# A conv, attention and expert tower: the delta rule without its queries on VectorE, and one stage per batch behind it

## The chip, the cores and the metric

One core of one Trainium2 chip runs the whole program in one launch. The metric is device time in microseconds (us) of that launch, as the median of several runs. The kernel before takes 2154.2 us.

## What is computed

The reference is a two-layer tower on an input of 8 batches, 64 channels and 750 positions. The width is 128, in 8 heads of 16. Everything is float32. Layer 0 is a convolution, an attention and a mixture of experts, and no line of it differs in the change. Layer 1 is a delta-rule attention followed by hashed routing to 64 experts:

```
q, k, v, beta = heads(x@Wq), heads(x@Wk), heads(x@Wv), sigmoid(heads(x@Wb))
q, k = q / norm(q), k / norm(k)
def step(S, (qt, kt, vt, bt)):                   # one S of 16x16 per batch and head
    pred = einsum('bhk,bhkv->bhv', kt, S)
    S = S + einsum('bhk,bhv->bhkv', kt, bt * (vt - pred))
    return S, einsum('bhk,bhkv->bhv', qt, S)     # the output of this position
y = layernorm(scan(step)) @ Wo
...
expert = floor(8 * (layernorm(h) @ W_hash.T)) mod 64     # 2 per token
# a token beyond an expert's capacity is dropped; then gelu(x @ W1[e] + b1[e]) @ W2[e] + b2[e]
```

## The kernel before

The program is a row of stages. Each is a function with a block of its own, all engines meet at a barrier between two of them, and inside a block semaphores alone set the order. The stages that matter here, in order:

**`delta_projections`** (L952). For each batch TensorE makes k, q, v and beta, ScalarE and VectorE normalise k and q, TensorE turns them so that features lie on partitions, ScalarE copies them to `turned` (L1060), and `kept` (L1103) on VectorE copies them once more into `kq_all`, where the 75 chunks of 10 positions come first. The rows of k also go to DRAM.

**`triangular_coefficients`** (L1151). For each batch, GpSimd multiplies k with itself shifted by 1 to 9 positions within each chunk (L1192), TensorE sums over the features of a head (L1206), and VectorE turns the sums into three 5x5 matrices per chunk: it scales (L1253, L1261), copies (L1274), does a forward substitution (L1279, L1283) and multiplies by beta (L1288). ScalarE copies one matrix (L1225), and a DMA of 2812.5 KB stores the batch in DRAM from one buffer.

**`delta_rule`** (L1307). The sequential part: 75 chunks, all 8 batches side by side, in two streams x = 0 and 1 of 4 batches each. A stream's step on a chunk runs in a ring over three engines:

- TensorE, `residuals` (L1433): state times the chunk's 10 keys and 10 queries, 16 matmuls of 32x32 by 20 columns, each in two passes (float32).
- VectorE: eight operations (L1524 to L1541) solve the 10x10 triangular system and end with the 32x32 transpose L1541 that gives `u_rows`. GpSimd has made the part with v ahead (L1391) and keeps the result (L1403).
- TensorE, `add_updates` (L1445): k times u into the state in PSUM.
- ScalarE, `new_state` (L1485): four masked copies of the state to SBUF. `keep_q` (L1475) copies the products with the queries to `o_all`.

ScalarE's program order in chunk c is `new_state(c-1, 1)`, `keep_q(c, 0)`, `new_state(c, 0)`, `keep_q(c, 1)`. Nothing on VectorE waits for a `keep_q`.

**`within_chunks`** (L1548) adds the part of the outputs that comes from positions of the same chunk: products on GpSimd, sums over heads on TensorE, a multiplication (L1609) and an addition (L1618) on VectorE. **`delta_output`** (L1623) turns the outputs, takes layernorm moments (L1708), projects by Wo (L1669) and adds the residual (L1730). A small layernorm stage follows.

**`route`** (L1750) normalises, scores and ranks the tokens in three groups of 16 tiles, and scatters them by 96 indirect DMAs of GpSimd (L1811). At its start SyncE issues the loads of the first 8 experts' weights and of all biases, so they land while the routing runs. **`experts`** (L1943) loads the tokens of 8 experts (L1973) and runs the 64 experts; ScalarE waits there for `biases` before its first instruction, and then for the weights.

## Time and profile before

| | us |
|---|---|
| median of 3 runs (2152.34 to 2157.66) | 2154.2 |
| the profiled execution: its own time | 2156.07 |
| its span, first to last instruction | 2154.2 |
| `delta_projections` | 110.8 |
| `triangular_coefficients` | 193.0 |
| `delta_rule` | 370.6 |
| `within_chunks` | 142.5 |
| `delta_output`, the layernorm stage and `route` | 259.1 |
| `experts` | 247.0 |

The stages are cut at their barriers, and the rest of the span lies ahead of them or in the final `combine`. PE is TensorE, PEld its weight loads, DVE is VectorE, ACT ScalarE, POOL GpSimd, SP SyncE. In a timeline row `x4` means that four instructions in a row were merged, and the brackets give the idle time ahead and what ended it. PEclk is the granted clock of TensorE as a share of 2.4 GHz.

### The profile page before, as it was taken

Reading aid. Unit: us, or ns where it says so; the run is one execution under the profiler, and the core shown is the slowest. Engines: PE = TensorE matmul, PEld = TensorE weight load, DVE = VectorE, ACT = ScalarE, POOL = GpSimd, SP = SyncE. Lnnn points to the kernel's source line nnn. Section 1 sums busy time; section 2 is a strip of 40 time slices with the busy share of each in tenths; the row PEclk is TensorE's granted clock in tenths of the full one; section 3 lists DMA queues with packets and bytes.
Section 4 is the critical chain, followed back from the end, with each engine's and each line's share of the span. In section 5 each row is a group of like instructions: output and inputs, shape, how many; then the busy total and the mean of one; then the engine's idle time right before and its main releaser. Section 6 shows DMA issues by size and latency. Waiting matters only on the chain. (4 is left out here: it accounts for less than half of the span.)

```text
span 2154.2 us, 55288 instructions
## 1 busy us (share of the span) xinstructions
PE 1355.2 (63%) x16900; PEld 900.4 (42%) x16900; DVE 1137.9 (53%) x3426; ACT 850.1 (39%) x2171; POOL 537.0 (25%) x647
## 2 busy tenths in 40 slices
PE   8553899999994677643425555556665500199991
PEld 4332333333333455422224444443325500199991
DVE  1487122222224137689957888887986840033333
ACT  1233788888882014400013333331002200177770
POOL 0023000000001000043312222226640187555551
PEclk9766899999996558777655555556776555599996
DMA  3023422222215101122332222220000411166756
GB/s 68 4 86 101 56 44 43 43 43 43 43 21 219 53 5 29 29 107 107 147 107 79 71 66 77 77 77 1 0 1 0 166 43 42 48 199 208 209 166 180
DMA packets 148753, 167.28 MB, mean 78 GB/s; under 512 B 44552, under 2 KB 125526, under 8 KB 146775
## 3 DMA queue, kind: packets, MB, share of 16 engines
q1 hardware_dynamic: 128958, 133.90, 23.1%
q0 software_dynamic: 13504, 26.54, 3.8%
q10 hardware_dynamic: 6232, 6.14, 1.1%
q8 instruction: 27, 0.44, 0.1%
q14 instruction: 32, 0.25, 0.0%
HBM read 101.60 MB, written 66.53 MB: 78 GB/s over the span
## 5 line engine op out<-in xcount | busy, mean ns | idle before, releaser
L668 ACT ACTIVATE att_e<-tower_banks,att_guard 125x750 f32<-125x750 f32 x384 | 339.5, 886 | 72.9 <-PE tower_banks L565 68.7
L565 PE MATMUL tower_banks<-att_piece_b,att_piece_a 96*125 96x375 bf16 x768 | 201.6, 349 | 26.2 <-DMA att_piece_b<-head_pieces 9.9
L1485 ACT ACTIVATE delta_state<-tower_banks,delta_masks 128x32 f32<-128x32 f32 x596 | 123.2, 289 | 220.4 <-PE tower_banks L1445 220.4
L590 PE MATMUL tower_banks<-att_e,att_values 125*32 125x187 f32 (+2 forms) x2816 | 196.6, 352 | 14.9 <-DVEq L733 14.7
L1433 PE MATMUL tower_banks<-delta_kq,delta_state 32*32 32x20 f32 x4800 | 106.1, 219 | 83.4 <-ACT delta_state L1485 80.7
L1994 POOL DMA_INDIRECT result_rows<-experts_y,experts_index x128 | 127.8, 999 | 118.9 <-DVE experts_y L2117 95.0
L1192 POOL TENSOR_TENSOR coef_products<-delta_values_kq_all 128x675 f32 (+8 forms) x72 | 68.9, 975 | 332.5 <-PEq L1200 230.3
L1445 PE MATMUL tower_banks<-delta_u_rows,delta_k_rows 10*32 10x32 f32 x4800 | 98.9, 238 | 80.3 <-DVE delta_u_rows L1541 47.7
L729 DVE COPY att_values<-attention_values_n 125x64 f32 (+1 forms) x96 | 18.8, 196 | 240.9 <-ACT att_e L668 218.3
L1206 PE MATMUL tower_banks<-coef_products,tower_block_sum 128*128 128x504 f32 (+5 forms) x192 | 72.7, 532 | 102.5 <-DVEq L1265 87.7
L565 PEld LDWEIGHTS tower_banks<-att_piece_b,att_piece_a 96*125 96x125 bf16 x768 | 81.0, 138 | 128.7 <-ACT att_e L668 100.0
L2064 ACT ACTIVATE experts_w_chunks<-routing_w 128x512 f32<-128x512 f32 x64 | 72.0, 1126 | 158.5 <-DMA experts_x<-slot_rows 158.5
L1433 PEld LDWEIGHTS tower_banks<-delta_kq,delta_state 32*32 32x32 f32 x4800 | 91.3, 146 | 101.3 <-issue 99.6
L1811 POOL DMA_INDIRECT slot_rows<-route_rows,route_slot_in x96 | 116.4, 1212 | 63.5 <-issue 34.5
L2072 ACT ACTIVATE experts_inner<-tower_banks,routing_b 128x240 f32<-128x240 f32 x256 | 105.5, 462 | 47.5 <-PE tower_banks L2027 47.4
L1586 PE MATMUL tower_banks<-within_products,tower_block_sum 128*128 128x510 f32 (+6 forms) x224 | 97.3, 560 | 40.5 <-DVEq L1614 36.7
L2035 PE MATMUL tower_banks<-routing_w,experts_inner 128*120 128x128 f32 x1024 | 122.3, 273 | 0.0
L1445 PEld LDWEIGHTS tower_banks<-delta_u_rows,delta_k_rows 10*32 10x32 f32 x4800 | 82.6, 148 | 93.2 <-issue 92.8
L817 POOL MEMSET expert_of_batch_zeros<- 128x2580 f32 x1 | 2.3, 2252 | 469.4 <-POOLq L63 469.4
L2027 PE MATMUL tower_banks<-experts_xT,experts_w_chunks 128*128 128x240 f32 x512 | 117.8, 374 | 1.3 <-DVE experts_xT L2109 1.3
L2035 PEld LDWEIGHTS tower_banks<-routing_w,experts_inner 128*120 128x120 f32 x1024 | 116.4, 183 | 0.0
L2015 PE MATMUL tower_banks<-tower_ident,experts_x 120*128 120x120 f32 x128 | 24.5, 273 | 130.5 <-DMA experts_x<-slot_rows 130.5
(245 smaller groups left out, 2695.8 us busy)
## 6 DMA issues: line engine op xcount, KB each, us to landing
routing_w<-moe_w SPq DMA_DIRECT2D x128, 256.0 KB
chunk_coefficients<-coef_out SPq DMA_DIRECT2D x8, 2812.5 KB
delta_coef<-chunk_coefficients SPq DMA_DIRECT2D x25, 900.0 KB
head_pieces<-heads_pieces SPq DMA_DIRECT2D x8, 1125.0 KB
att_piece_a<-head_pieces SPq DMA_DIRECT2D x96, 93.8 KB
att_piece_b<-head_pieces SPq DMA_DIRECT2D x96, 93.8 KB
slot_rows<-expert_of_batch_zeros POOLq DMA_DIRECT2D x6, 1290.0 KB
experts_x<-slot_rows SPq DMA_DIRECT2D x64, 120.9 KB
```

The lines of the kernel that those rows point to most:

```text
L565: mm = nc.tensor.matmul(psum[2 * (q % 2) + half][0:TT, 0:HALF], piece_a[:, g, q, j * TT:(j + 1) * TT], piece_b[:, g, q, half * HALF:(half ...
L590: mm = nc.tensor.matmul(psum[4 + half][32 * q:32 * q + 32, lo:hi], values[0:TT, s % EBUFS, q, :, :].rearrange("p a f -> p (a f)"), e[0:TT, ...
L668: nc.scalar.activation(e[0:TT, s % EBUFS, q, :].rearrange("p (a t) -> p a t", a=2), psum_banks[0:TT, 2 * (q % 2):2 * (q % 2) + 2, 0:HALF], ...
L1433: mm = nc.tensor.matmul(psum[2 * x + bank][rows, 2 * C * b:2 * C * (b + 1)], state[rows, b, :], kq[rows, u, b, :], start=True, stop=True)
L1445: mm = nc.tensor.matmul(state_bank(x, part)[32 * w:32 * w + 32, 32 * at:32 * at + 32], k_rows[rows, u, b, :], u_rows[rows, u, b, :], start ...
L1485: ins = nc.scalar.activation(state[:, lo:lo + BS // 2, F * head:F * head + F], state_bank(x, part).rearrange("p (b k) -> p b k", k=32)[:, ...
L1586: nc.tensor.matmul(psum[n % BANKS][:, 0:(hi - lo) * width], block_sum[:], products[:, d % BUFS, lo * width:hi * width], start=True, stop=T ...
L1811: nc.gpsimd.indirect_dma_start(slots_dram, bass.IndirectOffsetOnAxis(slot_in[0:TT, a, t:t + 1], 0), rows[0:TT, a, t, :], None, bounds_chec ...
L1994: nc.gpsimd.indirect_dma_start(pairs_dram, bass.IndirectOffsetOnAxis(index[0:HP, u, k:k + 1], 0), y[0:HP, u, k, :], None, bounds_check=B * ...
L2027: nc.tensor.matmul(psum[j][:, 0:SLOTS], w1_chunks[:, u % 2, j, :], xT[:, u % 2, :], start=True, stop=True).then_inc(s["inner_psum"], 1)
L2035: mm = nc.tensor.matmul(psum[6 + u % 2][0:HP, k * D:(k + 1) * D], inner[:, u % 2, j, k * HP:(k + 1) * HP], w2[:, u, j, :], start=(j == 0), ...
L2072: nc.scalar.activation(inner[:, u % 2, j, :], psum[j][:, 0:SLOTS], ACT.Gelu, bias=b1[:, bass.ds(e, 1), j:j + 1].rearrange("p o j -> p (o j ...
```

## The change

**Projections.** ScalarE writes k and minus q straight into `k_all` and `q_all`, laid out [batch, position]. The copies `kept` on VectorE are gone.

**Coefficients.** VectorE writes the negated products into `inv` itself, with no copy. The cross matrix is made by ScalarE from PSUM, 12 operations per batch, and ScalarE now frees the PSUM banks. The final multiplication is done row by row on the lower triangle. `out` has two buffers, which ScalarE sets to zero at the start (5625 elements per partition each).

**Delta rule.** The residual matmuls have the 10 keys alone. Four identity matmuls per stream put v into PSUM ahead of them. VectorE's step has seven operations. The second half of the residual reaches `coupling` by a ScalarE copy, `keep_rest`, which stands where `keep_q` stood. The fourth of VectorE's seven operations, the reduction to `w_x`, waits for it. Every sixth chunk ScalarE also copies the whole state to `snaps`.

**`finish`** takes the place of `within_chunks`, `delta_output`, the layernorm stage and `route`. It is written out without loops, 10 turns of 7 slots g. In a turn, batch b gets its outputs by attention over tiles of 60 positions: TensorE forms the dots of k and q (L1664), VectorE masks them (L1885), TensorE adds the part from the snapshots (L1679) and weighs u with the masked dots (L1691). Batch b-1 gets its moments, projection, residual and normalisation, and batch b-2 its routing and 12 scatters, all in the same turn.

**Experts.** The first loads of weights and biases stand in `experts`, behind its barrier.

```diff
 def kq_turned(b, which):                         # projections, ScalarE
-    nc.scalar.activation(turned[:, which, half * HALF:(half + 1) * HALF], psum[base + half][:, 0:HALF], ACT.Identity)
+    nc.scalar.activation((q_all if which else k_all)[:, bass.ds(b, 1), half * HALF:(half + 1) * HALF],
+                         psum[base + half][:, 0:HALF], ACT.Identity, scale=-1.0 if which else 1.0)
 ...
 # triangular_coefficients, ScalarE
+def body(b, u):
+    for n, (d, width, lo, hi) in enumerate(groups):
+        if n < NEG:
+            act.wait_ge(s["neg_ready"], 2 * (NEG * b + n + 1))
+        else:
+            act.wait_ge(s["dots_psum"], NG * b + n + 1)
+        nc.scalar.activation(out[:, u, lo:hi, at:at + (s1 - s0 - 1) * (SUB + 1) + 1:SUB + 1],
+                             dots[:, :, s0:s1], ACT.Identity, scale=-1.0).then_inc(s["cross_ready"], 1)
+        act.wait_ge(s["cross_ready"], NG * b + n + 1)
+        act.sem_inc(s["dots_free"], 1)
 ...
 def residuals(c, u, x, bank):                    # delta_rule, TensorE
-    pe.wait_ge(q_taken[x], c + 1)
+    pass_gate(pe, rest_kept[x], c + 1, gate)
+    for w in range(4):
+        nc.tensor.matmul(psum[2 * x + bank][rows, C * BS * x:C * BS * (x + 1)].rearrange("p (b t) -> p b t", t=C),
+                         ident[rows, rows], kv[rows, u, own(x), C:2 * C], start=True, stop=False, skip_group_check=True)
 ...
 # delta_rule, ScalarE
-def keep_q(c, x, bank):
-    pass_gate(act, r_taken[x], c + 1, act_gate)
+def keep_rest(c, x, bank):
+    pass_gate(act, first_made[x], c + 1, act_gate)
+    nc.scalar.activation(coupling[:, x, :, :, SUB], psum[2 * x + bank]...[:, :, SUB:C],
+                         ACT.Identity).then_inc(rest_kept[x], 1)
 def body(c, u, first, turn, half, uses, bank, tile):
     if not first:
         new_state(c - 1, 1)
+    if tile is not None:
+        nc.scalar.activation(snaps[...], state[...], ACT.Identity).then_inc(snap_kept, 1)
-    keep_q(c, 0, bank)
+    keep_rest(c, 0, bank)
     new_state(c, 0)
-    keep_q(c, 1, bank)
+    keep_rest(c, 1, bank)
 ...
 # delta_rule, VectorE, one stream
-first_terms[.., 0:SUB] = inv1 * k_s[.., 0:SUB]
-terms[.., SUB] = v_all + k_s[.., SUB:C]
-u_pad[.., 0:SUB] = reduce(first_terms)           # 10 wide, v's part by GpSimd
+nc.vector.tensor_tensor(p_x, inv1, along(r_1), ALU.mult).then_inc(first_made[x], 1)
+chain.link(nc.vector.tensor_reduce(u_pad[:, u, b, 0:SUB], p_x, AX.X, ALU.add))
 chain.link(nc.vector.tensor_tensor(terms[:, :, :, 0:SUB], cross, along(u_pad[:, u, b, 0:SUB]), ALU.mult))
+dve.wait_ge(rest_kept[x], c + 1 + 2)
 chain.link(nc.vector.tensor_reduce(w_x, terms, AX.X, ALU.add))
 chain.link(nc.vector.tensor_tensor(p_x, inv2, along(w_x), ALU.mult))
 chain.link(nc.vector.tensor_reduce(u_pad[:, u, b, SUB:C], p_x, AX.X, ALU.add))
 nc.vector.transpose(u_rows..., u_pad...).then_inc(u_ready[x], 1)
 ...
 # finish, TensorE
+for turn in range(B + 2):
+    b, p, pp = turn, turn - 1, turn - 2
+    for g in range(NG):                          # NG = 7
+        if now:
+            from_state(b, g + 1); dots(b, g + 1) # dots(b + 1, 0) at the last g
+            weigh(b, g)                          # waits for masked(b, g)
+        # g: 0 o_turned(p, 0), x_turned(pp, 1); 1 o_turned(p, 1), scores(pp); 2, 3 projected(p, 0 and 1);
+        #    4 ranks(pp), u_turned(b + 1, 0); 5 u_turned(b + 1, 1); 6 x_turned(p, 0)
+# finish, ScalarE, one turn: o_kept(p), x_kept(pp, 1), masked_queries(b + 1), root(p, 0), u_kept(b + 1, 0),
+#    root(p, 1), u_kept(b + 1, 1), second_rows(p), x_kept(p, 0)
 ...
 # experts, SyncE
 for u in range(U):
     load_x(u, u)
+    load_weights(sp, io, weights, u, u)
+    if u == 0:
+        sp.dma_start(b1[:], io["moe1_b1"]).then_inc(biases, 16)
+        sp.dma_start(b2[:], io["moe1_b2"].partition_broadcast(128)).then_inc(biases, 16)
```

How the instructions stand now, at three places. First ScalarE in the loop of `delta_rule`, a chunk and a half: the kernel before,

```order
L1475 ACTIVATE delta_values_o_all<-tower_banks 128x40
L1482 ISA
L1485 ACTIVATE delta_state<-tower_banks,delta_masks 128x2x16 x2
L1482 REGISTER_ALU
L1485 ACTIVATE delta_state<-tower_banks,delta_masks 128x2x16 x2
L1475 ISA
L1475 ACTIVATE delta_values_o_all<-tower_banks 128x40
```

and the change, where the copy into `delta_coupling` is `keep_rest`:

```order
L1485 ACTIVATE delta_values_snaps<-delta_state 128x256
L177 REGISTER_ALU
L1463 ACTIVATE delta_coupling<-tower_banks 128x20
L1470 REGISTER_ALU
L1473 ACTIVATE delta_state<-tower_banks,delta_masks 128x2x16 x4
L1463 ACTIVATE delta_coupling<-tower_banks 128x20
```

The order is the same; what stands behind the four state copies is now an input of VectorE. Second, TensorE in `finish`, slots g = 3 and 4 of a full turn:

```order
L1679 MATMUL tower_banks<-delta_values_q_all,delta_values_snaps 32x60 x8
L1664 MATMUL tower_banks<-finish_qm,delta_values_k_all 64x120 x4
L1664 MATMUL tower_banks<-finish_qm,delta_values_k_all 60x120 x4
L1691 MATMUL tower_banks<-finish_pm,finish_um 32x60 x16
L1715 MATMUL tower_banks<-finish_wc,finish_oT 125x128 x3
L1679 MATMUL tower_banks<-delta_values_q_all,delta_values_snaps 32x60 x8
L1664 MATMUL tower_banks<-finish_qm,delta_values_k_all 64x120 x4
L1664 MATMUL tower_banks<-finish_qm,delta_values_k_all 60x120 x4
L1691 MATMUL tower_banks<-finish_pm,finish_um 32x60 x16
L1745 MATMUL tower_banks<-finish_both,finish_earlier 125x384
```

Work of three batches is interleaved there, in three shapes of tile (64 or 60 wide, 32 wide, full). Third, SyncE at the start of `experts`:

```order
L2067 DMA experts_x<-slot_rows 120x2x129
L2031 DMA routing_w<-moe_w 128x512
L2033 DMA routing_w<-moe_w 128x512
L2073 DMA routing_b<-moe_b 128x256
L2074 DMA routing_b<-moe_b 128x8192
L2067 DMA experts_x<-slot_rows 120x2x129
```

All of these but the tokens `experts_x` stood in `route` before, ahead of the barrier.

## Rows read from the trace of the kernel before

**Rows 1.** Windows, one per stage: busy us (instructions) per engine, PEclk, DMA share, GB/s

```profile
212.00:660.00 448.00, 399.43 (x3872) 173.06 (x3872) 117.79 (x505) 363.70 (x770) 0.00 (x0) 0.97 0.29 42
795.80:906.60 110.80, 77.47 (x304) 53.68 (x304) 71.14 (x120) 41.55 (x96) 0.00 (x0) 0.81 0.11 30
906.60:1099.60 193.00, 72.75 (x192) 40.82 (x192) 163.76 (x310) 21.63 (x17) 68.94 (x72) 0.69 0.28 120
1099.60:1470.20 370.60, 205.01 (x9632) 174.08 (x9632) 298.13 (x1202) 137.77 (x746) 87.01 (x225) 0.50 0.27 71
1470.20:1612.70 142.50, 97.25 (x224) 44.67 (x224) 127.88 (x224) 0.00 (x0) 92.71 (x80) 0.79 0.00 0
1612.70:1871.80 259.10, 66.10 (x304) 59.04 (x304) 103.00 (x350) 27.98 (x43) 116.72 (x97) 0.53 0.19 58
1871.80:2118.80 247.00, 233.83 (x1664) 222.58 (x1664) 79.94 (x320) 179.25 (x327) 127.83 (x128) 0.96 0.59 176
```

**Rows 2.** Timeline of VectorE in the delta rule: start, duration, instruction

```profile
1300.42 0.31 DVE L1541 STREAM_TRANSPOSE delta_u_rows<-delta_u_pad 128x128 f32<-128x128 f32 x1
1300.66 0.22 DVE L1524 TENSOR_TENSOR delta_first_terms<-delta_coef,tower_banks 128x100 f32<-128x100 f32 x1
...
1301.52 0.27 DVE L1537 TENSOR_TENSOR delta_coupling<-delta_coef,delta_u_pad 128x100 f32<-128x100 f32 x1 [0.24 <-DVE delta_u_pad L1532]
1301.82 0.28 DVE L1538 TENSOR_REDUCE delta_coupled<-delta_coupling 128x20 f32<-128x120 f32 x1
...
1302.72 0.31 DVE L1541 STREAM_TRANSPOSE delta_u_rows<-delta_u_pad 128x128 f32<-128x128 f32 x1
```

**Rows 3.** Timeline of TensorE in the same stretch

```profile
1300.84 0.65 PE L1445 MATMUL tower_banks<-delta_u_rows,delta_k_rows 10*32 10x32 f32 x32 [0.97 <-issue]
1301.94 0.78 PE L1433 MATMUL tower_banks<-delta_kq,delta_state 32*32 32x20 f32 x32 [0.46 <-ACT delta_state L1485]
```

**Rows 4.** Timeline of ScalarE in the same stretch

```profile
1301.33 0.82 ACT L1485 ACTIVATE delta_state<-tower_banks,delta_masks 128x32 f32<-128x32 f32 x4 [1.93 <-PE tower_banks L1445]
1302.03 0.22 ACT L1475 ACTIVATE delta_values_o_all<-tower_banks 128x40 f32 x1
```

**Rows 5.** Timeline of VectorE in the projections: one copy of `kept`

```profile
838.13 0.94 DVE L1107 COPY delta_values_kq_all<-proj_turned 128x750 f32 x1 [0.36 <-DVE proj_kqn L1127]
```

**Rows 6.** VectorE in the coefficients: a group of all batches, then one batch's timeline

```profile
L1261 DVE TENSOR_SCALAR coef_cross<-tower_banks 128x300 f32<-128x300 f32 (+4 forms) x96 | 35.3, 426 | 0.1
990.29 4.29 DVE L1274 COPY coef_inv<-coef_neg 128x150 f32<-128x150 f32 x4 [0.24 <-DVE coef_cross L1261]
999.70 4.14 DVE L1288 TENSOR_TENSOR coef_out<-coef_inv,delta_rates_beta 128x1875 f32<-128x1875 f32 x2
```

**Rows 7.** ScalarE at the start of the coefficients; the stores, from the page's DMA issues

```profile
908.34 5.86 ACT L1221 ACTIVATE delta_rates_beta<-delta_rates_beta 128x750 f32<-128x750 f32 x8
923.81 1.82 ACT L1225 ACTIVATE coef_out<-coef_cross 128x1875 f32<-128x1875 f32 x1 [9.62 <-DVEq L1268]
chunk_coefficients<-coef_out SPq DMA_DIRECT2D x8, 2812.5 KB
```

**Rows 8.** The scatters of `route`: ns min/median/max, first and last start in us

```profile
L1811 POOL DMA_INDIRECT slot_rows<-route_rows,route_slot_in x96: 1188/1190/2240, 1716.8 to 1866.4; - x96
```

**Rows 9.** TensorE: two batches' projections by Wo; attention's 32-wide group (busy, mean ns)

```profile
1662.72 2.90 PE L1669 MATMUL tower_banks<-output_wc,output_oT 128*125 128x128 f32 x12 [1.99 <-DVEq L1734]
1667.32 1.55 PE L1669 MATMUL tower_banks<-output_wc,output_oT 128*125 128x128 f32 x12 [1.70 <-DVEq L1734]
L590 PE MATMUL tower_banks<-att_e,att_values 125*32 125x187 f32 (+2 forms) x2816 | 196.6, 352 | 14.9 <-DVEq L733 14.7
```

**Rows 10.** Timeline of VectorE: chained short operations of `route`; a product from PSUM in `within_chunks`

```profile
1738.46 3.59 DVE L1910 TENSOR_TENSOR route_prior<-route_prior,route_both 125x64 bf16<-125x64 bf16 x16
1512.76 0.68 DVE L1609 TENSOR_TENSOR within_terms<-tower_banks,delta_values_u_all 128x504 f32<-128x504 f32 x1
```

**Rows 11.** A window on the weight loads of `route`; ScalarE's first instruction in `experts`

```profile
1684.00:1710.00 26.00, 22.92 (x108) 21.90 (x109) 21.20 (x77) 9.84 (x18) 0.36 (x1) 0.50 0.88 334
1874.68 1.11 ACT L2064 ACTIVATE experts_w_chunks<-routing_w 128x512 f32<-128x512 f32 x1 [158.49 <-DMA experts_x<-slot_rows]
```

More of the change, by code:

```diff
@@ L1092, in _ @@
             def _(dve):
-                dve.sem_inc(s["kT_free"], 2)
                 def normalized(b):
@@ L1172, in triangular_coefficients, with pairs, squares @@
         RING = 6
-        assert len(groups) % RING == 0
+        NG = len(groups)
+        NEG = sum(d < SUB for d, _, _, _ in groups)
+        assert NG % RING == 0 and all(g[0] < SUB for g in groups[:NEG])
+        def pairs(eng, body):
+            with eng.Fori(0, B // 2) as i:
+                for u in range(2):
+                    body(2 * i + u, u)
+        def squares(u):
+            return out[:, u].rearrange("p c (k t s) -> p c k t s", t=SUB, s=SUB)[:, :, 0:3:2]
         with nc.Block() as block:
@@ L1369, in _, with body @@
                 sp.dma_start(masks[:], io["pair_masks"]).then_inc(loaded, 16)
-                def body(c, u, first, turn, half, uses, bank):
+                def body(c, u, first, turn, half, uses, bank, tile):
                     sp.wait_ge(rows_free, c + 1)
@@ L1452, in add_updates, with body @@
                         pe.sem_inc(rows_free, 1)
-                        pe.sem_inc(kq_free, 1)
-                def body(c, u, first, turn, half, uses, bank):
+                        pe.sem_inc(kv_free, 1)
+                def body(c, u, first, turn, half, uses, bank, tile):
                     residuals(c, u, 0, bank)
@@ L1504, in _, with body @@
                 dve.sem_inc(coef_free, 2)
-                dve.sem_inc(terms_free, RING)
-                def body(c, u, first, turn, half, uses, bank):
+                def body(c, u, first, turn, half, uses, bank, tile):
                     chain = Chain(dve, dve_chain, STREAMS * SOLVE * c + 1)
@@ L1623, in delta_output, with finish @@
-def delta_output(nc, io, h, stats, mean, rstd, o_all, psum, ident, ones):
-    with Memory(nc, "output") as m:
+STEP = 2 * RING * C
+TILES = [(0, RING * C)] + [(RING * C + STEP * i, STEP) for i in range(TURNS)]
+PAIRS_OF_TILES = [[(0, 0)]] + [[(0, 2 * g - 1), (64, 2 * g)] for g in range(1, TURNS // 2 + 1)]
+NG = len(PAIRS_OF_TILES)
+FRESH = 3
+def finish(nc, io, h, stats, mean, rstd, k_all, q_all, u_all, snaps, weights, slots_dram, banks, psum, ident, ones):
+    TURNED, SIDE = 7, 4
+    with Memory(nc, "finish") as m:
+        masks = m.sbuf("masks", [128, 2])
+        earlier = m.sbuf("earlier", [128, 128])
+        causal = m.sbuf("causal", [128, STEP])
+        qm = m.sbuf("qm", [128, 2, 2, L])
+        um = m.sbuf("um", [128, 2, NG, 2, F + D])
+        pm = m.sbuf("pm", [128, 2, 4, 2, STEP])
+        oT = m.sbuf("oT", [128, 2, L])
@@ new lines, in second_rows @@
+                def second_rows(p):
+                    act.wait_ge(s["rows_ready"], p + 1)
+                    nc.scalar.activation(rows[0:TT, p % FRESH, 1, :, 0:D], rows[0:TT, p % FRESH, 0, :, 0:D], ACT.Identity
+                                         ).then_inc(s["rows_copied"], 1)
+                masked_queries(0)
+                act.wait_ge(s["um_zeroed"], 1)
+                u_kept(0, 0)
+                u_kept(0, 1)
+                for turn in range(B + 2):
+                    b, p, pp = turn, turn - 1, turn - 2
+                    last, older, follows = 0 <= p < B, 0 <= pp < B, b + 1 < B
+                    if last:
+                        o_kept(p)
+                    if older:
+                        x_kept(pp, 1)
+                    if follows:
+                        masked_queries(b + 1)
+                    if last:
+                        root(p, 0)
+                    if follows:
+                        u_kept(b + 1, 0)
+                    if last:
+                        root(p, 1)
+                    if follows:
+                        u_kept(b + 1, 1)
+                    if last:
+                        second_rows(p)
+                        x_kept(p, 0)
@@ new lines, in residual @@
+                def residual(p, part):
+                    dve.wait_ge(s["z_psum"], 2 * p + part + 1)
+                    for t in range(HALF_TILES * part, HALF_TILES * (part + 1)):
+                        col = NT * p + t
+                        chain.add(nc.vector.scalar_tensor_tensor(
+                            out=h[0:TT, col, :], in0=third(TURNED, t, D)[0:TT], scalar=rstd[0:TT, col:col + 1],
+                            in1=h[0:TT, col, :], op0=ALU.mult, op1=ALU.add))
+                    chain.settle()
+                    dve.sem_inc(s["z_taken"], 1)
@@ L2224, in tower @@
                        "got": [a.sem(f"got_{u}") for u in range(EXPERTS_AHEAD)], "biases": a.sem("biases")}
-            route(nc, io, h, mean, rstd, weights, slots_dram, psum, ident, ones)
             experts(nc, io, weights, slots_dram, pairs_dram, psum, ident)
```

913 lines of the change are left out of this document (460 added, 453 removed).

## The prediction

> **What bounds the kernel now.** I read the windows of the stages first, because the barriers make the span a plain sum of stages, and a stage can be priced alone. The stages that the change touches take 110.8 + 193.0 + 370.6 + 142.5 + 259.1 + 247.0 = 1323.0 us of 2154.2 [rows 1]. In the coefficients VectorE is busy for 163.76 of 193.0 us, in `within_chunks` for 127.88 of 142.5: VectorE is the limit of both. In the delta rule it is busy for 298.13 of 370.6 us. From `delta_output` to `route` no engine is: VectorE has 103.00 and GpSimd 116.72 of 259.1, one after the other, and GpSimd's 96 scatters alone stretch from 1716.8 to 1866.4 [rows 8], one each 1.57 us. In `experts` TensorE is the limit (233.83 of 247.0).
>
> Next I read the timelines of one step of the delta rule, since a stage made of 150 equal half-steps (75 chunks, two streams) needs one to be understood. From one transpose to the other stream's transpose VectorE takes 1302.72 - 1300.42 = 2.30 us and is hardly ever idle [rows 2]; the mean over the stage is 370.6 / 150 = 2.47. Beside it runs the ring of the other engines: the updates start 0.42 after the transpose starts [rows 2, 3], the four state copies 0.49 after that, and `keep_q` 0.70 later, for 0.22 [rows 3, 4]. So `keep_q` ends 1302.25 - 1300.42 = 1.83 us after the transpose of the stream whose state is being renewed. Today nobody waits for that end.
>
> **The sum, part by part.** All of it is against the profiled execution (2156.07 us, span 2154.2), which lies within 0.1% of the median of the runs, 2154.2.
>
> *Projections, -3.* 16 copies of 0.94 us leave VectorE [rows 5], but VectorE is busy for only 71 of 110.8 us [rows 1] and the ring TensorE, ScalarE, VectorE stays. What surely goes is the pair behind the last batch, 2 x (0.94 + 0.36) = 2.6. Bounds 0 and, were all on the path, -15.
>
> *Coefficients, -63.* Per batch VectorE loses L1261, 35.3 / 8 = 4.4, and the copies, 4.3; the last product takes 4.14 for 3750 elements and does 2250 now, 2.5 plus some 0.25 for being five operations, a gain of 1.4 [rows 6]. Waits between L1261 and its neighbours go too, but waits for ScalarE come, so I count 10.1 less 1.0, from 193 / 8 = 24.1 (22 without start and end) to 13 per batch: 8 x 9.1 = 73. ScalarE's 12 small copies per batch, 0.22 for 40 elements [rows 4] and 1.82 for 1875 [rows 7], come to about 5 us and hide beside 13. The store, 2812.5 KB [rows 7] at the 334 GB/s of the weight loads [rows 11], takes 8.6 us and hides as well. At the start something is added: ScalarE first does its 5.86 us of sigmoids [rows 7] and now two fills of 5625 elements, 3 x 1.82 = 5.5 each, before it frees the first bank. That is +11, less 1 that VectorE spends anyway. Bounds -45 and -80.
>
> *Delta rule, +67.* VectorE alone would be faster. L1527 goes, the reduction over 10 becomes one over 5, and the gap of 0.24 before L1537 [rows 2] goes with its semaphore. Seven operations at 0.30 from start to start, the last 0.24, give 2.04 us instead of 2.30. But now the ring closes through `keep_rest`. It stands behind the other stream's four state copies in ScalarE's order, so it ends 1.83 us after that stream's transpose starts, and about 0.06 later the reduction to `w_x` may begin. From this reduction to the transpose VectorE needs 1302.72 - 1301.82 = 0.90 [rows 2]. A half-step is 1.83 + 0.06 + 0.90 = **2.80 us**, and VectorE, having come there after 0.24 + 3 x 0.30 = 1.1, waits 0.75 of it. This is a ring: making the residual matmuls narrower does not touch it, since they wait for the state in its other half. 150 x 2.80 = 420. The 12 snapshots stand on the same path, about 0.5 each (0.73 per 750 elements in a sigmoid [rows 7], and a wait for ScalarE's own end): 6. Start, first pass and coefficient waits are 370.6 - 150 x 2.30 = 26 now; I keep 12 of them, because a period of 16.8 us per three chunks leaves the coefficients more time to land than 14. Together 438. Bounds: -60 if `keep_rest` hides, +80 with all 26.
>
> *Behind the delta rule, -104.* 142.5 + 259.1 = 401.6 us become `finish`. VectorE in a full turn: the 103.00 us of [rows 1] are 12.9 per batch in 350 / 8 = 44 instructions; now 76 stand there, since one call on 48 columns became eight calls on 6. The 32 more cost 3.59 / 16 = 0.22 each [rows 10], 7.1. Seven masks of 480 elements at 0.65 (0.68 for 504 [rows 10]) are 4.5. Some 15 semaphore steps at the 0.24 of [rows 2] are 3.6. Together 28. TensorE: a pass of 128 columns takes 1.55 / 12 = 0.129 at 2.4 GHz and 2.90 / 12 = 0.242 at 1.2 GHz [rows 9], 1.0 and 1.9 ns a column. Attention's 32-wide tiles take 196.6 / 2816 = 0.070 for 187 columns at a clock of 0.97 [rows 1, 9], so tiles overlap 2.7 times. Dots (104 passes of 120), snapshots (96 of 60) and weighing (208 of 60) come to 30700 columns, 11.4 us; the full-size passes to 8.5. That is 20 a turn at 2.4 GHz and 38 at 1.2. The clock was 0.79 with TensorE 68% busy and 0.50 with the small tiles of the delta rule 55% busy [rows 1]; I take a mixture, 25 us, under VectorE's 28. At the seams, where `o_kept` and the second `root` are waited for, I add 4: **32 us a turn**. Six full turns are 192, turns 0, 1, 8 and 9 are 16 + 24 + 22 + 12, the start 9, and the last 12 scatters with their landing 12 x 1.57 + 4 = 23. Sum 298. The first 84 scatters (19 us a turn) hide. Bounds for a turn: 28 and 45, so 266 and 400.
>
> *Experts, +14.* ScalarE's first instruction comes 2.9 us into the stage [rows 1, 11], because weights and biases have landed. Now it waits for `biases`: the first tokens and weights (0.6 MB), 0.13 MB and the broadcast of 128 x 8192 floats, 4.2 MB. At 334 GB/s [rows 11] this is 15 us and 2 for issue and landing: 17 instead of 3. Behind it the stage stays at TensorE's pace with a DMA share of 0.59 [rows 1]. Bounds +8 and +25, if the other experts' loads share the way.
>
> -3 - 63 + 67 - 104 + 14 = -89, but the stages have one barrier less apiece where three became one, -3: **-92, 2062 us**.
>
> **Rivals.** *A, TensorE's clock: 2120.* The small tiles keep TensorE at 1.2 GHz, as in the delta rule [rows 1]. A turn is then TensorE's 38 plus seams, 40: six full turns at +8 and two at +5 give +58. For it speaks the delta rule's 0.50, against it attention's 0.97 with equally narrow tiles. A second cause has the same effect: each slot changes between three tile shapes, some 28 changes a turn, and if the array empties at each, 352 - 70 = 0.28 us [rows 9] are lost every time, 8 a turn. That hides at 2.4 GHz and gives 45 at 1.2. The Trainium skill, TensorEngine Tiling (Array Packing), Tiling Modes, says that changing the tiling mode drains TensorE, as distinct from changing the tile; no row here isolates that.
>
> *B, `keep_rest` hides: 1972.* If ScalarE's copy got through ahead of the state copies, a half-step would be VectorE's 2.04, or TensorE's ring of about 2.2: 150 x 2.2 + 6 + 12 = 348, 90 less than in the sum. Against it stands the program order of ScalarE.
>
> *C, slower: 2230.* The four dots of a tile write the same 64 columns of the array. If these do not overlap, 104 x 120 columns cost 12.5 us at 2.4 GHz or 23.7 at 1.2, instead of 4.6 or 8.7. At 1.2 GHz a turn is 38 + 15 = 53, and 8 turns at +21 give +168. The change is slower as soon as a turn exceeds 32 + 92 / 8 = 43.5 us. It needs both the missing overlap and the low clock.
>
> **How the numbers follow.** The forecast has a chance of 0.55, with 2010 to 2095 as its own range; A has 0.25, B 0.13, C 0.05, and 0.02 go to a turn near 43 us that leaves no difference. A measurement of this kernel can tell about 0.3% from no change. So faster 0.93, the same 0.02, slower 0.05. B and C together are the 2 in 10 that the range may leave out: 2000 to 2130.
>
> **What would show it right or wrong.** In the delta rule the transposes should be 2.8 us apart, with VectorE idle before the reduction to `w_x` and ScalarE's copy into `coupling` named as the releaser; the stage should take 430 to 445. If they are 2.2 apart, the ring was not closed. The coefficients should take about 130, with 13 us from batch to batch. `finish` should take 270 to 330, VectorE about 80% busy; TensorE nearly always busy at a clock of 0.5 would be A, and dots that follow each other 120 ns apart or more would be C. ScalarE's first instruction in `experts` should come some 17 us behind the barrier. A stage sum outside these bounds, or a `finish` over 390 us, would make the prediction wrong.

## The result, and the profile after

The change is slower, by 1.4%: 2183.2 us as the median of 4 runs (2176.87 to 2196.12), against 2153.3 for the kernel before beside it, a ratio of 1.0144 [1.0094, 1.0193]. The forecast was 2062, the range 2000 to 2130. The profiled execution took 2196.1 us, span 2194.3. In it the untouched stages were 22 us longer than in the profile of before, 18 of them in attention, which took 475.6 us there against 457 to 462 in every other kernel measured. So the touched stages are compared one by one. (The medians lie 30 us apart, the touched stages 18; the three other executions left no trace, so where their 12 us more went is open.)

The windows of the changed kernel, one per stage (projections, coefficients, delta rule, `finish`, `experts`; columns as in [rows 1]):

```profile
817.20:922.80 105.60, 74.42 (x304) 51.87 (x304) 56.30 (x104) 41.55 (x96) 0.00 (x0) 0.84 0.12 32
922.80:1078.30 155.50, 80.37 (x192) 44.77 (x192) 121.57 (x206) 60.44 (x107) 75.99 (x72) 0.74 0.35 148
1078.30:1610.50 532.20, 239.26 (x10832) 203.51 (x10832) 274.56 (x1052) 142.55 (x758) 54.72 (x225) 0.50 0.19 53
1610.50:1897.80 287.30, 176.71 (x3780) 131.03 (x3780) 177.67 (x672) 49.03 (x137) 121.58 (x105) 0.60 0.10 25
1897.80:2158.00 260.20, 231.89 (x1664) 221.10 (x1664) 80.08 (x320) 178.81 (x327) 127.86 (x128) 0.95 0.65 200
```

| stage | before | after | measured | predicted |
|---|---|---|---|---|
| projections | 110.8 | 105.6 | -5.2 | -3 |
| coefficients | 193.0 | 155.5 | -37.5 | -63 |
| delta rule | 370.6 | 532.2 | +161.6 | +67 |
| `finish`, barriers included | 401.6 | 287.3 | -114.3 | -107 |
| experts | 247.0 | 260.2 | +13.2 | +14 |
| sum | 1323.0 | 1340.8 | +17.8 | -92 |

Of the 110 us between the sums, 95 lie in the delta rule and 25 in the coefficients; the other three stages give 10 back. First the ring that was forecast. VectorE's timeline, from one transpose to the next, answers to [rows 2]:

```profile
1339.07 0.31 DVE L1526 STREAM_TRANSPOSE delta_u_rows<-delta_u_pad 128x128 f32<-128x128 f32 x1
...
1340.99 0.28 DVE L1523 TENSOR_REDUCE delta_coupled<-delta_coupling 128x20 f32<-128x120 f32 x1 [0.88 <-ACT delta_coupling L1463]
...
1341.89 0.31 DVE L1526 STREAM_TRANSPOSE delta_u_rows<-delta_u_pad 128x128 f32<-128x128 f32 x1
```

and ScalarE's, where L1463 is `keep_rest`, to [rows 4]:

```profile
1339.98 0.82 ACT L1473 ACTIVATE delta_state<-tower_banks,delta_masks 128x32 f32<-128x32 f32 x4 [1.84 <-PE tower_banks L1433]
1340.67 0.22 ACT L1463 ACTIVATE delta_coupling<-tower_banks 128x20 f32<-128x20 f32 x1
```

This is the predicted half-step: 2.82 us between transposes, the copy's end 1.82 behind the first of them, the reduction's start 0.10 later, 0.90 from there. But the stage's mean half-step is 3.50, not 2.8. Of the half-steps in the loop 83 take 2.8 us; most of the others take 3.2 to 4.3, and one in each round of the loop about 8. TensorE's timeline of such a stretch shows residual matmuls that stop in the middle of a group of 32, with no semaphore to wait for:

```profile
1344.31 0.36 PE L1412 MATMUL tower_banks<-delta_kv,tower_ident 32*32 32x40 f32 x8 [0.61 <-PE tower_banks L1433]
1344.46 0.61 PE L1421 MATMUL tower_banks<-delta_kv,delta_state 32*32 32x10 f32 x32
...
1346.89 0.65 PE L1421 MATMUL tower_banks<-delta_kv,delta_state 32*32 32x10 f32 x24 [0.21 <-ACT delta_state L1473]
1349.19 0.29 PE L1421 MATMUL tower_banks<-delta_kv,delta_state 32*32 32x10 f32 x8 [1.65 <-issue]
```

"issue" is idle time that nothing in the profile ended. The row that the prediction passed over is one on the DMA queues. Packets and MB of the instruction queue within the delta rule, for the kernel before and then for the change:

```profile
q8 instruction: 9, 0.15, 0.2%
```

```profile
q8 instruction: 109, 1.79, 1.4%
```

These 100 packets more, 16 KB each, are instructions. The six-chunk loop of TensorE is repeated 12 times. It had 1619 instructions by the trace (768 matmuls, 768 weight loads, the rest semaphores and registers) and has 1817 now, because two streams times six chunks times four identity matmuls of two passes add 96 of each, and the waits six. In every round nine packets come in (109 / 12), and a round takes 42 us. TensorE's branch back to the start of the loop shows the same (ns min/median/max; the last of the 12 is not taken):

```profile
L1350 PEldq COMPARE_BRANCH  x12: 83/3697/3928, 1140.8 to 1606.0; - x12
```

Before the change the median of this branch was 208 ns. The half-step of 8 us holds this stop and a second, shorter one. The theory for the runs: the loop has outgrown what TensorE holds of its program, so every round is loaded anew. The rivals: the extra matmuls themselves or the waits cost it, or the ring alone.

### The profile page after: what moved, and what is told of

It is laid out like the page before. It is cut to its first block and busy times, and to the rows that moved or that the text cites. A ratio compares the mean times of both kernels' runs of the same rounds, so it can differ in the third digit from the quotient of the medians.

```text
span 2194.3 us, 62107 instructions
## 1 busy us (share of the span) xinstructions
PE 1429.1 (65%) x21352; PEld 967.0 (44%) x21352; DVE 1003.5 (46%) x3254; ACT 915.4 (42%) x2367; POOL 424.7 (19%) x575
## 5 line engine op out<-in xcount | busy, mean ns | idle before, releaser
L565 PE MATMUL tower_banks<-att_piece_b,att_piece_a 96*125 96x375 bf16 x768 | 210.1, 362 | 26.3 <-DMA att_piece_b<-head_pieces 10.1
L590 PE MATMUL tower_banks<-att_e,att_values 125*32 125x187 f32 (+2 forms) x2816 | 205.4, 366 | 14.2 <-DVEq L733 14.0
L1421 PE MATMUL tower_banks<-delta_kv,delta_state 32*32 32x10 f32 x4800 | 111.4, 204 | 78.9 <-issue 65.7
L1627 POOL DMA_INDIRECT slot_rows<-finish_rows,finish_slot_in x96 | 116.3, 1212 | 157.7 <-issue 94.0
L1421 PEld LDWEIGHTS tower_banks<-delta_kv,delta_state 32*32 32x32 f32 x4800 | 95.8, 144 | 92.2 <-issue 90.2
L1188 POOL TENSOR_TENSOR coef_products<-delta_values_k_all 128x675 f32 (+8 forms) x72 | 76.0, 1071 | 288.7 <-PEq L1196 225.1
L2125 PE MATMUL tower_banks<-experts_xT,experts_w_chunks 128*128 128x240 f32 x512 | 116.2, 370 | 15.3 <-issue 14.6
L1412 PE MATMUL tower_banks<-delta_kv,tower_ident 32*32 32x40 f32 x1200 | 53.4, 261 | 88.4 <-PE tower_banks L1433 47.1
L1386 POOL COPY delta_values_v_all<-delta_u_pad 128x80 f32 (+1 forms) x75 | 19.2, 255 | 469.2 <-DVE delta_u_rows L1526 469.2
L590 PEld LDWEIGHTS tower_banks<-att_e,att_values 125*32 125x32 f32 x2816 | 57.3, 110 | 110.9 <-issue 108.3
L1523 DVE TENSOR_REDUCE delta_coupled<-delta_coupling 128x20 f32<-128x120 f32 x150 | 41.7, 278 | 137.0 <-ACT delta_coupling L1463 137.0
```

Source lines behind the costliest of these rows:

```text
L565: mm = nc.tensor.matmul(psum[2 * (q % 2) + half][0:TT, 0:HALF], piece_a[:, g, q, j * TT:(j + 1) * TT], piece_b[:, g, q, half * HALF:(half ...
L590: mm = nc.tensor.matmul(psum[4 + half][32 * q:32 * q + 32, lo:hi], values[0:TT, s % EBUFS, q, :, :].rearrange("p a f -> p (a f)"), e[0:TT, ...
L1421: mm = nc.tensor.matmul(psum[2 * x + bank][rows, C * b:C * (b + 1)], state[rows, b, :], kv[rows, u, b, 0:C], start=False, stop=True, skip_ ...
L1627: nc.gpsimd.indirect_dma_start(slots_dram, bass.IndirectOffsetOnAxis(slot_in[0:TT, b % FRESH, a, t:t + 1], 0), rows[0:TT, b % FRESH, a, t, ...
L2125: nc.tensor.matmul(psum[j][:, 0:SLOTS], w1_chunks[:, u % 2, j, :], xT[:, u % 2, :], start=True, stop=True).then_inc(s["inner_psum"], 1)
```

## The experiments

The first four were timed together: two parts of the change undone, one at a time and both, and the suspected cause put into the kernel before.

**One identity matmul.** The four 32x32 identity matmuls of a stream become one on the full array, so the loop has 1673 instructions:

```diff
-for w in range(4):
-    nc.tensor.matmul(psum[..][rows, ..], ident[rows, rows], kv[rows, u, own(x), C:2 * C], ...)
+nc.tensor.matmul(psum[..][:, ..], ident[:], kv[:, u, own(x), C:2 * C], ...)
```

> The changed kernel with the four 32x32 identity matmuls per stream and chunk made one of 128x128, the same sum. TensorE's loop over 6 chunks shrinks from 1817 to about 1675 instructions (the kernel before has 1619). Theory F (instruction fetches): the changed loop no longer fits in TensorE's instruction buffer, is fetched anew in each of the 12 rounds and stalls the ring of 2.82 us; the 155 instruction packets fall to about 60, the half-step stays at 2.82, the delta rule falls from 532 to 430-445 us and the kernel is 4% faster than before. Theory P (the identity matmuls' own time on TensorE is what lengthens every other half-step): a part of the gain at most, 480-510 us, with the packets as they were.

2084.5 us, ratio 0.9645 [0.9614, 0.9676]. The delta rule's window:

```profile
1057.40:1500.70 443.30, 277.18 (x9932) 241.18 (x9932) 272.19 (x1052) 142.28 (x758) 54.67 (x225) 0.50 0.23 59
```

the instruction packets in it:

```profile
q8 instruction: 10, 0.16, 0.2%
```

and the reduction to `w_x` in VectorE's groups of this stage (columns: busy, mean ns, idle before it):

```profile
L1521 DVE TENSOR_REDUCE delta_coupled<-delta_coupling 128x20 f32<-128x120 f32 x150 | 41.7, 278 | 127.3 <-ACT delta_coupling L1461 127.3
```

TensorE's branch at the loop's end:

```profile
L1350 PEldq COMPARE_BRANCH  x12: 76/208/208, 1118.4 to 1496.4; - x12
```

The fetches are gone and 88.9 us with them, although TensorE is busy for 38 us more. What is left is the ring, 127.3 us of waiting for `keep_rest`, and the stage is the 438 of the prediction within 6 us.

**The copy first.** ScalarE's order is `keep_rest(c, 0)`, `new_state(c-1, 1)`, `keep_rest(c, 1)`, `new_state(c, 0)`, and it waits for its snapshot before it goes on; the loop of TensorE is that of the change.

```diff
 def body(c, u, first, turn, half, uses, bank, tile):
+    keep_rest(c, 0, bank)
     if not first:
         new_state(c - 1, 1)
 ...
-    keep_rest(c, 0, bank)
-    new_state(c, 0)
     keep_rest(c, 1, bank)
+    new_state(c, 0)
```

> The changed kernel with ScalarE's two copies keep_rest put ahead of the other stream's state copies. Theory R (the ring through ScalarE's order sets 2.82 us): undisturbed half-steps fall to 2.1-2.3 us, VectorE no longer waits for ScalarE's copy; with the instruction fetches unchanged (about 155 packets) the stage falls by up to 150 x 0.6 = 90 us, less if the fetches then set the pace, so 440-490. Rival: the ring is TensorE's (state, residuals, updates), then the half-steps stay near 2.8.

2137.8 us, ratio 0.9899 [0.9862, 0.9935]. The delta rule took 491.5 us, with the same 109 packets. In VectorE's groups the wait has moved from the reduction (137.0 us in the change, 11.4 here) to the first operation of a half-step, which waits for the residuals:

```profile
L1524 DVE TENSOR_REDUCE delta_coupled<-delta_coupling 128x20 f32<-128x120 f32 x150 | 41.7, 278 | 11.4
...
L1519 DVE TENSOR_TENSOR delta_prod<-delta_coef,tower_banks 128x100 f32<-128x100 f32 x150 | 36.9, 246 | 172.1 <-PE tower_banks L1421 164.1 <-DMA delta_coef<-chunk_coefficients 6.2 <-POOL delta_values_v_all L1386 1.7
```

The shortest half-steps are 1.98 us here and the mean is 3.22. The short ones stand between ones of up to 8.9, so 1.98 is not a pace that the stage could keep; the next run shows that pace. So ScalarE's program order closes the ring, and with the ring open the fetches still make the stage long.

**Both.**

> e1 and e2 together. If both theories hold, the delta rule takes 150 x 2.2 + 20 = 350 us or less, below the 370.6 of the kernel before, and the whole kernel about 2000 us (-7%). If the causes overlap, e3 is no better than the better of the two.

2017.4 us, ratio 0.9329 [0.93, 0.9359]. The delta rule:

```profile
1056.80:1430.70 373.90, 272.22 (x9932) 237.25 (x9932) 282.52 (x1052) 150.51 (x758) 54.41 (x225) 0.50 0.27 70
```

Undone alone, the fetches were worth 88.9 us and the order 40.7; together they are worth 158.3. Once the ring is open, the fetches are worth 491.5 - 373.9 = 117.6: behind the slow ring a part of each hid. But the 350 us that were expected did not come. A round takes 28.5 us, 2.38 a half-step (from 2.07 to 2.68 in a settled round), against 28.4 before the change, and the stage is no shorter than the 370.6 of [rows 1]. TensorE's own order now holds it back:

```profile
1301.99 0.62 PE L1410 MATMUL tower_banks<-delta_kv,tower_ident 128*128 128x40 f32 x2 [0.63 <-PE tower_banks L1431]
1302.54 0.62 PE L1419 MATMUL tower_banks<-delta_kv,delta_state 32*32 32x10 f32 x32
```

The identity matmul waits for the end of the updates, as the narrow ones do, but then holds up the residuals by 0.55 us, where the narrow ones take 0.15 (1344.31 to 1344.46 above).

**The kernel before with idle matmuls.** Four per stream and chunk, whose result nobody reads, at the change's count of 1817 instructions. TensorE's existing wait for `q_taken` stands ahead of them as before, now as an instruction of its own (`pass_gate`), as in the change.

```diff
+for w in range(4):
+    nc.tensor.matmul(psum[2 * x + bank][rows, 256:256 + C * BS], ident[rows, rows],
+                     kq[rows, u, 0:2, :]..., start=True, stop=True)
```

> The kernel before with four idle identity matmuls per stream and chunk added on TensorE (their results are read by nobody), so that its loop has about as many instructions as the changed one. Theory F: instruction packets rise from 27 to about 130 and the delta rule from 370 to 440-480 us, although TensorE was busy for only 55% of it. Theory P: the added 0.36 us per half-step hides or costs itself, 370-420 us, with packets near 27.

2288.5 us, ratio 1.0592 [1.057, 1.0613]. Its delta rule:

```profile
1099.80:1604.20 504.40, 237.44 (x10832) 200.32 (x10832) 301.51 (x1202) 138.86 (x746) 89.07 (x225) 0.50 0.21 55
```

133.8 us more than in [rows 1], in a kernel without the change's ring and more than the 440 to 480 us expected, again with 109 packets; the branch at the loop's end has a median of 3882 ns. This leaves two readings, the count of instructions or the matmuls themselves. Two more sizes separate them.

**Three idle matmuls**, 1769 instructions:

> As e4, but with three idle identity matmuls instead of four, 1769 instructions in TensorE's loop (four: 1817 with fetches in every round; e1's 1673: none after the first). Tells where the loop stops fitting. Theory F: either about 27 to 60 packets and a delta rule of 375-400 us, or over 110 and 480-505; nothing in between. A rival by which the extra matmuls cost by their number would give three quarters of e4's 133 us, 470.

One run: 2289.0 us. The delta rule took 496.8 us, with 109 packets: no quarter of the loss came back with a quarter of the matmuls.

**Two idle matmuls**, 1721 instructions (1769 less 48; the expectation has some 1715):

> The kernel before with two idle 32x32 matmuls per stream and chunk in TensorE's loop instead of three or four. The six-chunk loop then holds some 1715 instructions of TensorE, between the 1673 of e3_both (no fetch after the first pass) and the 1769 of e8_padded3 (eight fetches a round). Two idle matmuls also wait for `keep_q` like three and four did, so the ring is the same. If what e4 and e8 lost is the fetching, then this one either shows about 55 instruction packets and a delta rule of 370 to 430 us, or the same 127 packets and some 490 us: a step, by the packets. If the loss comes from the matmuls themselves or from the added wait, it should lie on the line through four (503.6) and three (496.0), so at about 488 us whatever the packets say.

One run: 2221.5 us, and 433.0 us in the delta rule instead of the 488 that a straight line through the other two gives, with half as many packets:

```profile
q8 instruction: 55, 0.90, 0.9%
```

This is neither of the two outcomes expected for the fetches: the whole kernel has 73 packets, where the kernel before has 27 and the one with four idle matmuls 127, and 433.0 lies just above the 370 to 430. It shows more than either. The packets come in every second round. Cut at TensorE's branch back to the loop's start, four rounds in a row are:

```profile
1188.60:1228.30 39.70, 18.18 (x839) 15.52 (x834) 23.91 (x96) 11.29 (x60) 7.61 (x19) 0.50 0.22 58
1228.30:1257.50 29.20, 17.91 (x826) 15.33 (x819) 24.58 (x98) 10.97 (x60) 6.50 (x17) 0.50 0.25 69
1257.50:1296.90 39.40, 18.40 (x837) 15.63 (x833) 24.14 (x97) 11.26 (x60) 7.69 (x19) 0.50 0.22 59
1296.90:1325.70 28.80, 17.92 (x825) 15.33 (x820) 24.17 (x98) 10.96 (x60) 6.61 (x17) 0.50 0.25 70
```

The program of all four is the same, and so is the clock (the counts differ a little, as the cuts fall within groups that are under way); the first and third load nine packets each, the others none. A round with loading costs 10.5 us more, and one without takes 29.0, against 28.4 for six chunks of the kernel before: the idle matmuls and their wait cost 0.6. With three idle matmuls 11 rounds load anew (the first round is loaded in every version): 11 x 10.5 = 116, and 12 x 0.6 = 7, of the 126.2 that they cost (496.8 - 370.6). TensorE's branch at the loop's end is short and long in turn, as the packets come. Its times over the stage, and then the two longest stops of the third of these rounds, one at its start and one near its end:

```profile
L1360 PEldq COMPARE_BRANCH  x12: 76/223/4660, 1159.3 to 1532.0; - x12
```

```profile
1262.04 0.34 PE L1429 MATMUL tower_banks<-delta_kq,tower_ident 32*32 32x40 f32 x4 [4.09 <-issue]
...
1296.44 0.35 PE L1437 MATMUL tower_banks<-delta_kq,delta_state 32*32 32x20 f32 x11 [2.89 <-issue]
```

So the same instructions, in one execution, are slow in the rounds that are loaded and not in the others. That leaves no room for the matmuls themselves.

**Values early.** On top of both edits, a stream's identity matmul stands ahead of the other stream's updates, where TensorE would wait anyway, and the release of the key buffers moved behind the next residuals.

```diff
 values(c, u, 0, bank); residuals(c, u, 0, bank)
+values(c, u, 1, bank)
 if not first:
     add_updates(c - 1, (u - 1) % RING, 1, None)
-values(c, u, 1, bank)
 residuals(c, u, 1, bank)
```

> e3 with TensorE's order changed: the identity matmul of a stream stands ahead of the other stream's updates, and the wait for finished updates, which only frees buffers, stands behind the next residuals. Theory: what is left in e3 is TensorE's own order, a wait of 0.63 us on its own updates and an identity matmul of 0.62 us on the path in every second half-step (2.4 against 2.1). Then half-steps fall to 2.05-2.15 us and the delta rule from 373 to 335-350 us, VectorE being the limit; whole kernel 1980-1990 us. Rival: VectorE is the limit already, no change from e3.

2008.6 us, ratio 0.9319 [0.9278, 0.936]; the delta rule took 362.5 us, 11 less than with both edits alone (the ratios of the whole kernel do not tell the two apart). That is short of what was expected: the two full-array passes stay in TensorE's sequence, ahead of the residuals of one stream and the updates of the other:

```profile
1302.31 0.65 PE L1410 MATMUL tower_banks<-delta_kv,tower_ident 128*128 128x40 f32 x2
1302.89 0.65 PE L1433 MATMUL tower_banks<-delta_u_rows,delta_k_rows 10*32 10x32 f32 x32
```

**Biases later.** The broadcast of `b2`, 4.2 MB, is issued behind the second expert's weights, and ScalarE waits for `b1` alone.

```diff
 if u == 0:
-    sp.dma_start(b1[:], io["moe1_b1"]).then_inc(biases, 16)
+    sp.dma_start(b1[:], io["moe1_b1"]).then_inc(first_bias, 16)
+if u == 1:
     sp.dma_start(b2[:], io["moe1_b2"].partition_broadcast(128)).then_inc(biases, 16)
```

> e5, and in experts the broadcast of the second biases (4.2 MB) is issued behind the second expert's weights, and ScalarE waits for the first biases alone. Theory: ScalarE's first instruction moves from 18 us behind the barrier to about 6, the stall moves to VectorE's first addition of biases, and the stage gets 5-8 us shorter than 260. Rival: the DMA engines work on all loads at once, so the order of issue changes nothing: within 2 us.

2003.2 us, ratio 0.9281 [0.9265, 0.9296], the fastest version, 7% under the kernel before; the intervals do not tell it from the version without this edit. `experts` took 257.8 us instead of 258.8. ScalarE starts 4.8 us into the stage instead of 18, and then waits for the third expert's weights, which now come behind the biases:

```profile
1715.79 1.11 ACT L2171 ACTIVATE experts_w_chunks<-routing_w 128x512 f32<-128x512 f32 x1 [48.53 <-DMA routing_b<-moe_b]
...
1732.56 1.12 ACT L2171 ACTIVATE experts_w_chunks<-routing_w 128x512 f32<-128x512 f32 x1 [10.62 <-DMA routing_w<-moe_w]
```

So the order of issue moved the stall and hardly shortened the stage, which fits a stall that comes from the bytes that `route` used to hide. A version that loads them earlier was not tried.

**GpSimd and VectorE apart.** In the coefficients GpSimd starts a batch's products only when VectorE is done with the batch before; the rest is the version with early values.

```diff
 for b in range(B):                                    # GpSimd
+    pass_gate(pool, s["turn"], b + 1, s["gate"])
 ...
 dve.sem_inc(s["out_ready"], 1)                        # VectorE, end of a batch
+dve.sem_inc(s["turn"], 1)
```

> e5 with GpSimd held back in the coefficient stage: it starts a batch's products only when VectorE has finished the batch before, so that the two no longer work side by side. Theory K (contention: VectorE's substitution, 5.0 us a batch before, takes 8.0 beside GpSimd's products): the operations of L1275 and L1279 go back to 0.63-0.97 us each, 5.0-5.2 a batch; the stage does not get shorter, since GpSimd's time is no longer hidden, 150-170 us. Rival (the layout in inv, without the copy, is what is slow): the durations stay at 1.2-1.8 us.

One run: 2007.3 us; the stage is 159.3 us long, against 154.8 without the edit. VectorE's groups of the stage, first those of the change:

```profile
L1279 DVE TENSOR_TENSOR coef_inv<-coef_inv,coef_term 128x450 f32<-128x450 f32 (+1 forms) x24 | 33.3, 1387 | 0.8
L1283 DVE TENSOR_TENSOR coef_out<-coef_inv,delta_rates_beta 128x150 f32<-128x150 f32 (+4 forms) x40 | 32.5, 881 | 1.1
L1275 DVE TENSOR_TENSOR coef_term<-coef_inv 128x450 f32<-128x450 f32 (+1 forms) x24 | 26.4, 1098 | 0.8
L1264 DVE SCALAR_TENSOR_TENSOR coef_inv<-tower_banks,delta_rates_beta 128x224 f32<-128x224 f32 (+6 forms) x112 | 25.3, 342 | 20.2 <-PE tower_banks L1202 15.3 <-DVE coef_out L1283 4.5 <-DVE coef_inv L1250 0.5
```

then those of this run, two lines further down in the code:

```profile
L1266 DVE SCALAR_TENSOR_TENSOR coef_inv<-tower_banks,delta_rates_beta 128x224 f32<-128x224 f32 (+6 forms) x112 | 27.2, 347 | 49.5 <-PE tower_banks L1204 48.9
L1285 DVE TENSOR_TENSOR coef_out<-coef_inv,delta_rates_beta 128x150 f32<-128x150 f32 (+4 forms) x40 | 23.7, 666 | 1.1
L1281 DVE TENSOR_TENSOR coef_inv<-coef_inv,coef_term 128x450 f32<-128x450 f32 (+1 forms) x24 | 21.1, 880 | 0.8
L1277 DVE TENSOR_TENSOR coef_term<-coef_inv 128x450 f32<-128x450 f32 (+1 forms) x24 | 20.5, 854 | 0.8
```

By starts and durations in the traces, GpSimd's products lie beside 65% of the time of the three groups with two operands in SBUF in the change, and beside 30% here, since a batch's last products still meet its first substitution. The three take 65.3 us here and 92.2 in the change, while the group that reads PSUM hardly changes (27.2 and 25.3). The 27 us come back as waits for TensorE, whose products now come later, 48.9 instead of 15.3. So the overlap slows VectorE and is still the better of the two.

## Why the prediction was wrong, and where it was right

**Delta rule: the failing step** is "150 x 2.80 = 420". The 2.80 was right (2.82 measured, and 443.3 for the 438 of the stage once the fetches were out). The multiplication was not: it took every half-step as undisturbed, and gave the eight identity matmuls per chunk no price as instructions. A loop of 1817 instead of 1619 is no longer kept by TensorE from one round to the next, and loading it anew in every round costs 89 us on top of the slow ring. The term came out at +161.6 instead of +67, beyond its upper bound. The Trainium skill, Runtime: NRT & Kernel Launch, Instruction fetch mechanics, gives TensorE 128 KiB, 2048 instructions, refilled in blocks of 16 KiB, and calls the cost of crossing a block mostly hidden. The packets agree with the block (1.79 MB in 109). The rest doesn't: in a loop, 1673 instructions are loaded once, 1721 every second round, 1769 and 1817 in every round, all of them below 2048, and a round's loading costs 10.5 us. Why the limit lies between 1673 and 1721, and whether it moves with the place of the loop's start in a block, was not tried. The count of the loop, and its growth by an eighth, could have been read before the prediction; a price for it could not, since no stage of before loads instructions in a loop.

**Rival B, `keep_rest` hides,** named the right cure. With its copy ahead of the state copies and nothing loading, a half-step takes 2.38 us on average, not 2.04 or 2.2, and the 348 us for the stage were out of reach in every version; 362.5 was the least. "TensorE's ring of about 2.2" left out the identity matmuls in TensorE's own sequence.

**Coefficients, -63 predicted, -37.5 measured,** outside the bounds. The step that failed is "to 13 per batch": the pieces that stay were taken at their durations of before. From one batch's substitution to the next it takes 16.8 us (22.2 before). Busy time is 117.5 / 8 = 14.7 per batch; of the 20.2 us of waits 10.1 are the one at the start, which the forecast had as +11, and the rest are 1.3 per batch. The substitution took (22.0 + 20.0) / 8 = 5.3 per batch before, by its groups in VectorE's profile of that stage, and takes 7.5 now; the final product was put at 2.75 and takes 4.1. The run with GpSimd apart shows the cause: there they take 5.2 and 3.0. By taking out L1261 and L1274 of [rows 6], the change pressed VectorE's remaining work against GpSimd's products, which slow it: these lay beside 8% of the time of substitution and final product before, and beside 65% now. One step of the substitution with GpSimd at work beside it, in the change:

```profile
996.11 7.15 POOL L1188 TENSOR_TENSOR coef_products<-delta_values_k_all 128x675 f32 x5 [0.22 <-PEq L1208]
998.47 1.47 DVE L1275 TENSOR_TENSOR coef_term<-coef_inv 128x450 f32<-128x450 f32 x1
```

and the same step before, when GpSimd had ended:

```profile
989.71 4.53 POOL L1192 TENSOR_TENSOR coef_products<-delta_values_kq_all 128x600 f32 x4
998.27 0.63 DVE L1279 TENSOR_TENSOR coef_term<-coef_inv,coef_neg 128x450 f32<-128x450 f32 x1
```

It takes 0.63 in the run with GpSimd apart as well. The Trainium skill, SBUF — State Buffer, Who interferes with whom, says that a VectorE operation with two SBUF inputs and a GpSimd operation that reads SBUF exclude each other on a shared port pair; the groups agree, in that only those with two SBUF inputs changed.

**Projections** gave 5.2 instead of 3, inside the bounds.

**`finish`, -107 predicted, -114 measured.** A turn in VectorE's timeline, from one moment computation to the same of the next batch:

```profile
1720.75 0.69 DVE L1900 BATCH_NORM_STATS2 tower_stats<-tower_banks 125x6 f32<-125x128 f32 x3 [0.78 <-PE tower_banks L1706]
...
1725.39 0.66 DVE L1885 TENSOR_TENSOR finish_pm<-tower_banks,finish_causal 124x480 f32<-124x480 f32 x1 [0.29 <-DVE finish_expert L1949]
...
1749.90 0.69 DVE L1900 BATCH_NORM_STATS2 tower_stats<-tower_banks 125x6 f32<-125x128 f32 x3 [0.78 <-PE tower_banks L1706]
```

29.2 us instead of 32, a mask at the 0.65 that was assumed. The turn's window:

```profile
1720.75:1749.90 29.15, 22.19 (x473) 16.62 (x474) 21.73 (x83) 5.80 (x17) 15.04 (x14) 0.62 0.12 30
```

VectorE is busy for 21.7 us of it (75%, and 62% of the stage, not the "about 80%"), TensorE for 22.2. TensorE in the same turn:

```profile
1723.51 0.70 PE L1664 MATMUL tower_banks<-finish_qm,delta_values_k_all 32*64 32x120 f32 x16
...
1731.89 0.46 PE L1664 MATMUL tower_banks<-finish_qm,delta_values_k_all 32*64 32x120 f32 x16 [2.59 <-DVE finish_pm L1885]
```

Sixteen passes of 120 columns take 0.70 us or 0.46, by the clock. One behind the other, 1920 columns at the 1.0 ns of [rows 9] would take 1.9. So dots overlap, which refutes **rival C**. The granted clock was 0.60 in the stage, so the low level was frequent, as A has it, but TensorE is idle for a quarter of the turn and waits 2.59 us for a mask, so **rival A**, a TensorE that is nearly always busy, did not come about. The forecast's "25 us, under VectorE's 28" came out as 22.2 and, with its 3.6 of semaphore steps taken off, 21.7 instead of 24.4. Which of the two engines sets the pace, no run isolates. The result lies on C's side, slower, for a reason that none of the cases held.

**Experts.** ScalarE's first instruction came 18.1 us behind the barrier (17 predicted), with the biases named as the releaser, and the stage is 13.2 us longer (14):

```profile
1915.92 1.11 ACT L2162 ACTIVATE experts_w_chunks<-routing_w 128x512 f32<-128x512 f32 x1 [61.60 <-DMA routing_b<-moe_b]
```

The chance of 0.93 for faster rested on terms with bounds, but all of these were bounds on working or on waiting for a named event, and a stall of neither kind had no case. With the forecast's own delta rule the touched stages would have come to 1340.8 - 94.6 = 1246, 77 us less than before; the version with one identity matmul, whose ring is that of the forecast, took 2084.5 us, inside the forecast's own 2010 to 2095.

## What to carry to other kernels

Count an engine's instructions per round of a loop before adding to it, and compare the instruction queue's packets: here the step from 1619 to 1769 on TensorE cost 126 us, and in the change replacing four small matmuls by one wide one took the loading away again, though the array was busy for longer. When a copy becomes an input of the critical path, its place in its engine's program order must change too. And an engine's remaining operations keep their old durations only if their neighbours on the other engines stay the same.

## What the hardware showed that was not expected

- TensorE's program is loaded in packets of 16 KB. A loop of 1673 instructions was loaded once in 12 rounds, one of 1721 in every second round (9 packets), those of 1769 and 1817 in every round. Loading cost 10.5 us a round: some 4 us at the branch back to the start, which takes 0.21 us where nothing is loaded and 3.4 to 5.2 where it is, and up to 2.89 us in one piece in the middle of a group of matmuls. The profile mostly puts this down as "issue".
- One full-array pass pair of 40 columns takes 0.62 to 0.65 us until its end and delays the 32x32 passes behind it by 0.55 to 0.58 us; eight 32x32 passes of the same columns take 0.36 and delay them by 0.15 (all at a granted clock of 0.50).
- 32 passes of 32x32 by 10 columns end 0.61 us after the first starts, 19 ns each, at a granted clock of 0.50.
- VectorE's operations with two operands in SBUF take longer beside GpSimd's products: one of 450 elements 1.47 us instead of 0.63, and over the stage 92.2 us with 65% of the time beside them against 65.3 with 30%.
